# Soft experts of a fused model kernel: 192 channels contracted as 128 plus paired 64s, column groups in the second layer, and one straight run through experts and combination

**Profile.** One profiled execution on the slowest core, in us unless ns is written; L12 is line 12 of the kernel. 1 busy time (PEld: TensorE's weight loads), 2 busy tenths in 40 slices (PEclk: granted clock), 3 DMA queues, 4 the chain that ended last, 5 costly groups with the idle time before them and its releaser, 6 DMA issues. The chain is left out here.

```text
span 1484.4 us, 27693 instructions
## 1 busy us (share of the span) xinstructions
PE 1329.7 (90%) x10115; PEld 913.7 (62%) x10115; DVE 924.6 (62%) x2251; ACT 738.7 (50%) x1539; POOL 372.4 (25%) x424
## 2 busy tenths in 40 slices
PE   4899999798889998899999988898878887889988
PEld 3433333456357776677777767776643443889988
DVE  6578885413577775898888878878757765000001
ACT  1436656131234442788888847676542332434433
POOL 6400000000167775556665600000003223000000
PEclk8989999789889999999999999999879999999999
DMA  3432210000413334434434522121040000599931
GB/s 91 125 88 65 65 49 18 24 1 1 112 45 120 124 123 150 129 92 134 128 100 132 141 58 65 38 61 37 1 139 22 1 0 1 139 253 271 296 94 43
DMA packets 113234, 132.62 MB, mean 89 GB/s; under 512 B 27613, under 2 KB 98892, under 8 KB 113020
## 3 DMA queue, kind: packets, MB, share of 16 engines
q1 hardware_dynamic: 111580, 129.48, 30.9%
q0 software_dynamic: 1536, 1.59, 0.4%
HBM read 91.42 MB, written 37.88 MB: 87 GB/s over the span
## 5 line engine op out<-in xcount | busy, mean ns | idle before, releaser
L2297 POOL TENSOR_TENSOR m_cw<-m_E,m_f 128x1024 f32<-128x1024 f32 x16 | 45.1, 2817 | 358.2 <-DVE m_f L2242 358.2
L637 DVE TENSOR_REDUCE mx<-bank 128x1 f32<-128x512 f32 x192 | 119.5, 681 | 17.4 <-PE bank L559 17.1
L697 ACT ACTIVATE PT<-bank 128x1024 f32<-128x1024 f32 x96 | 94.2, 1022 | 67.9 <-PE bank L575 67.2
L1729 POOL TENSOR_SCALAR r_grD<-gr 32x192 f32<-32x192 f32 x192 | 101.5, 529 | 99.8 <-DVE gr L1623 52.9
L2382 DVE TENSOR_TENSOR x_eo<-bank,b 128x192 f32<-128x192 f32 x32 | 11.4, 358 | 162.7 <-PE bank L2359 162.7
L2348 PE MATMUL bank<-slT,w 96*128 x768 | 93.8, 281 | 7.6 <-DMA b<-in_m_b 3.9
L2370 ACT ACTIVATE x_g<-bank,w 128x128 f32<-128x128 f32 x192 | 53.0, 375 | 95.0 <-PE bank L2348 95.0
L1460 PE MATMUL bank<-r_grD,ek 128*128 128x256 f32 x384 | 100.0, 396 | 0.0
L2348 PEld LDWEIGHTS bank<-slT,w 96*128 96x128 f32 x768 | 91.2, 196 | 10.7 <-issue 10.7
L1460 PEld LDWEIGHTS bank<-r_grD,ek 128*128 128x128 f32 x384 | 67.7, 189 | 9.3
L559 PE MATMUL bank<-K,Q 97*128 97x512 bf16 x192 | 68.0, 405 | 5.4 <-DVE mx L637 3.9
(11 more groups left out here) (359 smaller groups left out, 3154.0 us busy)
## 6 DMA issues: line engine op xcount, KB each, us to landing
w<-in_m_w SPq DMA_DIRECT2D x32, 579.0 KB, 6.6
w<-in_m_w SPq DMA_DIRECT2D x32, 576.0 KB, 6.1
k_d<-p_krows SPq DMA_DIRECT2D x48, 256.0 KB, 2.8
ek<-k_d SPq DMA_DIRECT2D x32, 384.0 KB
tgt<-c_d SPq DMA_DIRECT2D x33, 196.0 KB
c_d<-p_rows SPq DMA_DIRECT2D x32, 196.0 KB, 2.9
g_d<-gr SPq DMA_DIRECT2D x32, 192.0 KB
o_G<-g_d SPq DMA_DIRECT2D x32, 192.0 KB, 3.0
```

Source lines behind the costliest of these rows:

```text
L637: v.tensor_reduce(mx[u % 2][:, j // 4, j % 4:j % 4 + 1], slot(f"A{u}.{j}"), AX.X, ALU.max).then_inc(*dve.did(f"max{u}.{j}"))
L697: a.activation(PT[kt % 2][:, 2 * hp:2 * hp + 2, :], STB[s % 2][:, :, :], ACT.Exp, scale=DH ** -0.5)\
L1729: last = g_.tensor_scalar(grD[g][rr, :, b, :], b3(gr[j % RING][rr, cols(g)]), 0.0, None, ALU.bypass)
```

**Timings so far.**

| | us |
|---|---|
| median of 3 runs (lowest, highest) | 1489.01 (1481.67, 1489.25) |
| span of the profiled execution | 1484.4 |

**Reference program.**

```python
h = h + _L1_ffn_ref(_layernorm(h, axis=-1), L1_ffn_phi, L1_ffn_scale, L1_ffn_w1, L1_ffn_b1, L1_ffn_w2, L1_ffn_b2)
...
    xn = _l2norm(x, axis=2)
    phin = scale * _l2norm(phi, axis=0)
    logits = jnp.einsum('bld,des->bles', xn, phin)
    d_w = jax.nn.softmax(logits, axis=-1)
    c_w = jax.nn.softmax(logits.reshape(b, l, E * S), axis=-1)
    slots = jnp.einsum('bld,bles->besd', xn, d_w)
    h = jax.nn.gelu(jnp.einsum('besd,edh->besh', slots, w1) + b1[:, None, :], approximate=False)
    eo = jnp.einsum('besh,ehd->besd', h, w2) + b2[:, None, :]
    eo = eo.reshape(b, E * S, d)
    return jnp.einsum('bkd,blk->bld', eo, c_w)
```

**Modification.**

- Channels are split as 128 and 64. In the logits and the first layer, the products over the last 64 channels come in pairs: one uses rows 0 to 63 of the array, the other rows 64 to 127, each into a bank of its own. GpSimd copies the last 64 channels a second time so that both row halves hold them.
- The slots of the last 64 channels are made in two column halves of one bank (even experts in columns 0 to 63, odd ones in 64 to 127).
- The second layer is done for four experts at a time. Each expert has a group of 32 columns of the array and its own moving weights, so the result is already in the layout that the combination wants. The DMAs that moved it are gone.
- Weights come in 32 blocks of 1.18 MB through a ring of five; both biases are loaded once.
- Experts and combination are one block without loops; the combination reads its weights where they lie, and ScalarE's copies are gone.
- The logits of a tile are now all made before the transposes, and the logit banks are four instead of three.

```diff
-XE = 4
-W2C = HC * D + HC
-
-
-def load_expert(sp, M, ins, r, e):
-
-    sp.dma_start(M["w1"][r][:, :, :], ins["m_w1"][bass.ds(e, 1)].rearrange("a p k n -> (a p) k n")).then_inc(M["w_in"][r], 16)
-    sp.dma_start(M["w2"][r][:, :], ins["m_w2"][bass.ds(e, 1)].rearrange("a p n -> (a p) n")).then_inc(M["w_in"][r], 16)
-    sp.dma_start(M["b2"][r][:, :], ins["m_b2"][bass.ds(e, 1), :].to_broadcast([P, D])).then_inc(M["w_in"][r], 16)
+PAIRS2, QUADS2 = E2 // 2, E2 // 4
+LO = D - P
+HALVES = HC // 2
+WBLK = 3 * H2
+RINGW = 5
+
+
+def block_order():
+
+    order = [("up", 0), ("up", 1)]
+    for j in range(2, PAIRS2 + 2):
+        order += [("up", j)] if j < PAIRS2 else []
+        order.append(("down", j - 2))
+    return order
+
+
+BLOCKS = block_order()
+
+
+def load_block(sp, M, ins, k):
+
+    kind, j = BLOCKS[k]
+    sp.dma_start(M["wb"][k % RINGW][:, :], ins["m_w1" if kind == "up" else "m_w2"][j]).then_inc(M["w_in"][k % RINGW], 16)
...
-        xs, xT = sb("m_xs", [P, XB * TB, D]), [sb(f"m_xT{r}", [DC, KC, N]) for r in range(2)]
-        phi = sb("m_phi", [DC, KC, SL])
+        xs, xT = sb("m_xs", [P, XB * TB, 2 * P]), [sb(f"m_xT{r}", [P, KC, N]) for r in range(2)]
+        phi, phi_lo = sb("m_phi", [P, SL]), sb("m_phil", [P, SL // 2])
...
-        LB, SB_, CB = ps[0:3], ps[3:7], ps[7]
+        LB, SB_, CB = ps[0:4], ps[4:7], ps[7]
...
+                for hf in range(2):
+                    sp.dma_start(phi_lo[hf * LO:(hf + 1) * LO, :], M["phin_d"][P:D, sl(hf)]).then_inc(loaded, 16)
+                sp.dma_start(M["b1"][:, :, :], ins["m_b1"].rearrange("p (e c) -> p e c", c=HC)).then_inc(M["bias_in"], 16)
+                sp.dma_start(M["b2"][:, :, :], ins["m_b2"].rearrange("p (q d) -> p q d", d=D)).then_inc(M["bias_in"], 16)
+                for k in range(RINGW):
+                    load_block(sp, M, ins, k)
+                sp.wait_ge(loaded, 48)
+                sp.wait_ge(M["bias_in"], 32)
...
+                def logits(i):
+                    if i % TB == 0:
+                        t_.wait_ge(*act.at(f"xT{i // TB}.1"))
+                    x = xT[i // TB % 2][:, :, (i % TB) * P:(i % TB + 1) * P]
+                    for hf in range(2):
+                        if i >= 2:
+                            t_.wait_ge(*dve.at(f"sub{i - 2}.{hf}"))
+                        t_.matmul(lbank(i, hf), x[:, 0, :], phi[:, sl(hf)], start=True, stop=False, skip_group_check=True)
+                    for c in range(2):
+                        for hf in range(2):
+                            rr = slice(hf * LO, (hf + 1) * LO)
+                            cc = slice(c * PIECE, (c + 1) * PIECE)
+                            last = t_.matmul(lbank(i, hf)[:, cc], x[rr, 1, :], phi_lo[rr, cc], start=False, stop=(c == 1),
+                                             skip_group_check=True)
+                            if c:
+                                last.then_inc(*pe.did(f"L{i}.{hf}"))
+
+                def slots(n):
+                    t = n % TB
+                    t_.wait_ge(*dve.at(f"dw{n}"))
+                    if t == 0 and n:
+                        t_.wait_ge(*act.at(f"sl{n // TB - 1}.2"))
+                    for hf in range(2):
+                        t_.matmul(SB_[hf], xs_of(n)[:, 0:P], dw[n % 2][:, sl(hf)], start=(t == 0), stop=(t == TB - 1), skip_group_check=True)
+                    for c in range(2):
+                        for par in range(2):
+                            last = t_.matmul(SB_[2][par * LO:(par + 1) * LO, c * PIECE:(c + 1) * PIECE], xs_of(n)[:, P:D],
+                                             by_parity(dw[n % 2][:, :], par)[:, 8 * c:8 * c + 8, :], start=(t == 0 and c == 0),
+                                             stop=(t == TB - 1), skip_group_check=True)
+                    last.then_inc(*pe.did(f"S{n}"))
...
                 for i in I:
                     n, b = i - 2, turn_at(i)
-                    for hf in range(2):
-                        if i < TILES:
-                            if i % TB == 0 and hf == 0:
-                                t_.wait_ge(*act.at(f"xT{i // TB}.1"))
-                            k = 2 * i + hf - 3
-                            if k >= 0:
-                                t_.wait_ge(*dve.at(f"sub{k // 2}.{k % 2}"))
-                            for kc in range(KC):
-                                last = t_.matmul(lbank(i, hf), xT[i // TB % 2][:, kc, (i % TB) * P:(i % TB + 1) * P], phi[:, kc, sl(hf)],
-                                                 start=(kc == 0), stop=(kc == 1))
-                            last.then_inc(*pe.did(f"L{i}.{hf}"))
-                        if n >= 0:
+                    if i < TILES:
+                        logits(i)
+                    if n >= 0:
+                        for hf in range(2):
                             t_.wait_ge(*pool.at(f"cw{n}"))
                             free_c(f"cT{n}.{hf}")
                             for j in range(4):
                                 last = t_.transpose(CB[:, j * P:(j + 1) * P], cw[n % 2][:, (4 * hf + j) * P:(4 * hf + j + 1) * P], ident[:, :])
                             last.then_inc(*pe.did(f"C{n}.{hf}"))
-                    for kc in range(KC):
-                        if n >= 0:
-                            t = n % TB
-                            t_.wait_ge(*dve.at(f"dw{n}"))
-                            if t == 0 and n:
-                                t_.wait_ge(*act.at(f"sl{n // TB - 1}.{2 * kc + 1}"))
-                            for hf in range(2):
-                                last = t_.matmul(SB_[2 * kc + hf][0:DC, :], xs_of(n)[:, kc * DC:(kc + 1) * DC], dw[n % 2][:, sl(hf)],
-                                                 start=(t == 0), stop=(t == TB - 1), skip_group_check=True)
-                            last.then_inc(*pe.did(f"S{n}.{kc}"))
-                        if b:
+                        slots(n)
+                    if b:
+                        for kc in range(KC):
                             turn(b, kc)
...
-                        for kc in range(KC):
-                            a.wait_ge(*pe.at(f"S{n}.{kc}"))
-                            for hf in range(2):
-                                a.activation(slT[:, kc, 16 * hf:16 * hf + 16, n // TB * S2:(n // TB + 1) * S2], e3(SB_[2 * kc + hf][0:DC, :]),
-                                             ACT.Copy).then_inc(*act.did(f"sl{n // TB}.{2 * kc + hf}"))
+                        a.wait_ge(*pe.at(f"S{n}"))
+                        bb = slice(n // TB * S2, (n // TB + 1) * S2)
+                        for hf in range(2):
+                            a.activation(sl_hi[:, 16 * hf:16 * hf + 16, bb], e3(SB_[hf]), ACT.Copy).then_inc(*act.did(f"sl{n // TB}.{hf}"))
+                        a.activation(sl_lo[:, :, bb], e3(SB_[2]), ACT.Copy).then_inc(*act.did(f"sl{n // TB}.2"))
 
             @block.gpsimd
             def _(g):
                 pool.open(g)
+
+                def double(b):
+                    g.wait_ge(scaled, b + 1)
+                    part = xs[:, b % XB * TB:(b % XB + 1) * TB, :]
+                    g.tensor_scalar(part[:, :, D:2 * P], part[:, :, P:D], 0.0, None, ALU.bypass).then_inc(doubled, 1)
+
+                double(0)
                 for n in range(TILES):
+                    if n in (0, TB, TB + 1):
+                        double((0, TB, TB + 1).index(n) + 1)
...
+def moe_experts(nc, M, ins, out):
...
+        RG = 8
+        gT = [sb(f"x_g{i}", [P, HC, P]) for i in range(RG)]
...
+        bank_of = lambda i, c: ps[2 * i + c // HALVES][:, (c % HALVES) * P:(c % HALVES + 1) * P]
+        eo_bank = lambda q, b: ps[4 + 2 * (q % 2) + b // 2][:, (b % 2) * D:(b % 2 + 1) * D]
...
+                for k in range(RINGW, len(BLOCKS)):
+                    kind, j = BLOCKS[k - RINGW]
+                    sp.wait_ge(*pe.at(f"H{j}.1" if kind == "up" else f"E{j}"))
+                    load_block(sp, M, ins, k)
+                for b in range(B):
+                    sp.wait_ge(*dve.at(f"add{b * TB + TB - 1}"))
+                    sp.dma_start(out[b:b + 1].rearrange("a (t p) d -> p (a t) d", p=P), rows(h, b * TB, TB)).then_inc(stored, 16)
...
+                def up(j):
+                    w = arrived("up", j)
+                    for i in range(2):
+                        for c in range(HC):
+                            if j and c % HALVES == 0:
+                                t_.wait_ge(*act.at(f"G{2 * (j - 1) + i}.{c // HALVES}"))
+                            t_.matmul(bank_of(i, c), w[:, i * H2 + c * P:i * H2 + (c + 1) * P], sl_hi[:, 2 * j + i, :],
+                                      start=(c % HALVES == 0), stop=False, skip_group_check=True)
+                    for c in range(HC):
+                        for i in range(2):
+                            rr = slice(i * LO, (i + 1) * LO)
+                            last = t_.matmul(bank_of(i, c), w[rr, 2 * H2 + c * P:2 * H2 + (c + 1) * P], sl_lo[rr, j, :],
```

(113 more changed lines are left out.)

112 lines of the change are left out of this document (24 added, 88 removed).

**Outcome.** New time over old: 0.972, so faster.

The changed kernel took 1443.03 us, the median of 4 runs (1442.68 to 1444.9), beside 1489.13 us for the kernel before on the same chip: a ratio of 0.972, with a 95% interval of 0.967 to 0.977. That is 46 us less. The profiled execution has a span of 1441.2 us.

What follows compares the result with a forecast made beforehand. The prediction took TensorE to bound the changed dispatch and experts. Its terms, 23 + 17 - 5 + 7 = 42 us off, with a little more if row halves overlap better, gave 1445 us, range 1422 to 1467.

Steps and rivals of the forecast that it cites:

- Dispatch: Logits and slots in the dispatch: pairing takes some 25 us off TensorE, of which 23 us are counted as time saved.
- VectorE as the next limit: In the dispatch: VectorE, busy 116.6 us, limits next, and the chain through GpSimd's weights keeps some of its waits.
- First layer: First layer of the experts: row halves turn half of its 93.8 us into 30, which saves 17 us.
- a factor of 1.56 for two row halves: Price for the first layer: row-half matmuls cost 78 ns against 122 ns, a factor of 1.56 for two.
- Second layer: Second layer of the experts: four times the matmuls at a quarter of the width, 67.6 us become 77; 5 lost counted.
- a factor of 3.5 from the attention: Price for the second layer: 32-column matmuls of the attention cost 133 ns, full-width ones 465 ns, 3.5 for four groups.
- The rival, overlap only two deep: Second layer: 32-column groups overlap two deep with changing weights, taking 135 us, whole time about 1510 us; slower given 0.04.
- the waits of the first layer: In the experts: 7.6 us of waits turn into similar ones, since both experts of a pair share one set of banks.
- Between experts and combination: Before the combination: one straight block takes away 7.0 us; the combination's 44.1 us of matmuls stay.
- the moves were not off the path: Result moves and copies before the combination: the prediction held that those that vanish were off the path.
- 27 blocks at 242 GB/s: Weight loads in the experts: 27 blocks of 1.18 MB at 242 GB/s take 132 us and should just fit.

**Why the prediction was right, and where it was not.**

The forecast was 1445 us, 44 us less than before, and the time was 1443 us. The direction holds, and so does the gain of the first layer, but several terms were off and made up for each other, so that the 2 us between forecast and time are luck. By stages the change saves 52 us: 19.4 in the dispatch, 23.0 in the experts, 6.6 between them and the combination, 2.9 in the last stage. The medians show 46. The untouched part ahead of the dispatch begins it anywhere from 1091.3 to 1103.0 us in the traces, and only one trace of the kernel before was read, so it is not known how the other 6 us fall on the stages.

**The main cause is that TensorE, which is busy nearly all the time in the experts, got less to do there, and that the dispatch lost a loop.** In the experts it was busy for 154.6 of 160.5 us before and for 135.6 of 137.5 us after. With the 64-row matmuls of the first layer put one half after the other, the changed kernel took 1456.3 us instead of 1443.0 (0.982 of the time before instead of 0.972) and its experts 153.3 us instead of 137.5: 15.8 us are the overlap of row halves. In the dispatch, the kernel before with nothing changed but the order (all logits of a tile ahead of the transposes) went from 174.8 to 160.3 us, so the order brings most of the 19.4 us. Of the 14.5 us about 9 are the shorter tile (8.86 instead of 9.40 us) and the rest goes with a higher clock in that trace (0.98 instead of 0.94). Pairs and the fourth logit bank shorten the tile to 8.38 us, an estimated 8 us in 16 tiles.

**Dispatch: size nearly right, mechanism wrong.** The prediction took about 25 us of matmuls off TensorE and counted 23 us of it as time, with VectorE as the next limit. TensorE's matmuls did not set the pace before. A tile took 9.40 us, the sum of GpSimd's weights (2.95), the first transposes (0.50), the second half of the logits behind them (1.92) and VectorE up to the next factors (4.03), while TensorE stood still for 1.4 us in most tiles. The step that failed is to read the row of VectorE's 30.9 us of waits for logits as a lack of TensorE time; those logits were themselves waiting for GpSimd. When the paired part of the logits was put behind the first transposes again, with all pairs kept, a tile took 10.06 us and the stage 187.5 us instead of 155.4. VectorE also did not become the only limit. In the changed kernel TensorE waits 0.78 us in each tile for ScalarE to empty the bank of the transposes, because the second half of the logits no longer fills that time. With the wide matmuls of the slots put there, the stage fell to 150.6 us; the 12.5 us of waits were gone, but 8.8 us came back as waits for GpSimd's weights.

**First layer: right.** The prediction took a factor of 1.56 for two row halves from short groups elsewhere and expected 93.8 us to lose 17. The rows of the groups show 93.8 us before and 47.6 + 25.7 = 73.3 us after, but those of before hold time at a lower clock and the end of every group, which the next one overlaps. From start to start and at full clock, one expert before and two experts after look like this:

```profile
1417.81 2.84 PE L2348 MATMUL bank<-slT,w 96*128 x24
1420.49 2.12 PE L2359 MATMUL bank<-w,x_g 128*128 128x192 f32 x12
1422.44 2.84 PE L2348 MATMUL bank<-slT,w 96*128 x24
```

```profile
1278.19 2.94 PE L2393 MATMUL bank<-sl_hi,wb 128*128 128x128 f32 x24
1281.07 1.61 PE L2398 MATMUL bank<-sl_lo,wb 64*128 64x128 f32 x24
1282.61 4.11 PE L2416 MATMUL bank<-wb,x_g 128*32 128x192 f32 x96
1286.64 2.94 PE L2393 MATMUL bank<-sl_hi,wb 128*128 128x128 f32 x24
```

The first layer of two experts went from 2 x 2.68 = 5.36 us to 2.88 + 1.54 = 4.42 us, which is 15 us in 16 pairs of experts. With the row halves one after the other it took 0.99 us more for each pair, 5.41 us and so as much as before.

**Second layer: the term was too large.** The prediction counted 5 us lost, by a factor of 3.5 from the attention. The rows of the groups show 65.3 us where the full width had cost 67.6, but that too is clock and ends of groups. From start to start two experts took 2 x 1.95 = 3.90 us before and take 4.03 us now, so 2 us are lost. The last 288 records, which follow each other without a change to another layout, take 11.83 us, 3.94 us for 96. Four column groups with different moving weights therefore work at 4 x 3.90 / 3.94 = 4.0 times the rate of one. The Trainium skill, in TensorEngine Tiling (Array Packing), section Overview, gives up to four times for dimensions of at most 32; the trace agrees, with the 4.0. The factor of the attention came from groups of eight records between matmuls that use all columns. Such a group took 1.00 us from start to start (123.83 to 124.83), where two full-width records of the same 512 columns take 0.86, so the change of layout that is priced below falls on every eight records there and on every 96 here. The rival, overlap only two deep, did not happen in this order. When the four batches of one expert follow each other, the group took 141.9 us, near the 135 us of that rival, and one execution 1516.1 us.

**Waits and clock in the experts: put at nothing, and worth about 10 us.** The first layer saved 15 us and the second lost 2, which makes 13 of the 23 us. The prediction expected the waits of the first layer to turn into similar ones. Inside the stage they were 5.6 us before, 3.9 of them for the loads of an expert, whose bias landed last, and are 1.9 us now. TensorE also ran slower in two stretches before: at the start of the stage 48 records took 7.09 us instead of 5.36, at a granted clock of 0.76, and from 1336.54 us one expert took 6.38 us instead of 4.63, at 0.73. That is 3.5 us more. Both traces of the old experts have a clock below 1.00 over the stage (0.98 and 0.96), the changed experts 1.00 in seven traces of eight and 0.99 in the other; which of the differences raises it was not tried. The other 3 us were not resolved.

**Between experts and combination: right sum, wrong reason.** The 7 us went away, but the moves were not off the path, where the prediction had put them. A block boundary alone cost 1.5 us when the combination was made a block of its own again. The other 5 us, by difference, were the last moves landing and the first copy. The pause had a second price, which the prediction put at nothing. TensorE's granted clock was 0.50 from 1436.2 to 1440.0 us, which is 1.2 GHz, and the 256 matmuls of the combination took 44.1 us; after the pause of 1.5 us the clock stayed at 1.00 and they took 41.8.

**DMA: no limit.** The prediction expected 27 blocks at 242 GB/s just to fit. They fitted with room, and the DMA engines were busy for only 66% of the stage at 234 GB/s (89% at 242 before). TensorE has no wait for a weight block in the trace.

**Cost of changing the layout of the array, not in the prediction.** Eight wide records of 512 columns in a row take 3.43 us, so four take 1.72. In the changed kernel four of them with narrow ones behind take 1.91 us from start to start, which is 0.2 us for each change, as the timeline shows:

```profile
1167.09 1.98 PE L2162 MATMUL bank<-m_phi,m_xT 128*128 128x512 f32 x4
1169.00 1.13 PE L2167 MATMUL bank<-m_phil,m_xT 64*128 64x256 f32 x8
```

By the Trainium skill, TensorEngine Tiling (Array Packing), section Key Properties, changing the tiling mode, and not just the tile, drains TensorE; the trace agrees, as 0.2 us are lost at each such change. The changed dispatch has four changes in a tile, 64 in all, so an estimated 13 us of its 125.5 us of TensorE time. With the pairs of the dispatch undone and twice as many changes, TensorE's busy time rose to 167.7 us and the stage from 155.4 to 188.5 us.

**What to carry to other kernels.**

Where an engine waits for TensorE, look at what TensorE itself waited for just before: add up one period of the timeline, and if it closes through another engine, move work out from behind that wait before making it smaller. Narrow matmuls pay when neighbours in program order use different parts of the array, in long series with few changes of layout. Between two blocks, look for what has to drain (moves, first copies) rather than for the boundary.

**What the hardware showed beyond expectation.**

- Column groups ordered in runs of four matmuls on one group cost 92 ns a record (141.9 us for 1536), against 43 ns in turn and 176 ns for full-width records of the same 192 columns (67.6 us for 384). Whether that is an overlap that is left or a lower cost of narrow records was not tried.
- The DMA engines moved more for the same busy share after the change: 234 GB/s at a share of 0.66, so an estimated 355 GB/s at full share, with 9.2 KB for each partition, against 242 at 0.89, so 272, with rows of 4.6 and 6.1 KB beside small moves and broadcasts. Row length was not separated from the moves and broadcasts that went away.
- The part ahead of the dispatch, which no edit touched, moved its start by up to 11.7 us between executions, so effects of a few microseconds had to be read by stage and not from the total.
- Busy time by group misled by several microseconds: 32 groups of the first layer show 2.84 us each, but the next group starts after 2.68, and a stretch at a lower clock is in the sum. Starts of neighbouring groups at the same granted clock gave prices that add up.
